# Second phase's weight pieces in another order, their source words fetched in two halves; layer-0 matrix summed in place

## The edit

The seven pieces of a strip are made in the order B11, B21, T3, B22, T1, T2, T4 in place of B11, T3, B22, T1, B21, T2, T4. The words n11 and n21 (one DMA) are now fetched again after the second piece, and n12 and n22 (another DMA) after the fourth; before, both were fetched after the fifth. The last combination (T4 = n21 - e2) has a tile of its own, e3, and is made in `make_next`; before, it overwrote e1 after the fourth piece. Beside it, the layer-0 matrix is summed with the identity in place (the tile wc is gone, and the load of the next matrix waits for the low part of the one before), and w_tops has 8 columns instead of 128.

```diff
--- before.py
+++ after.py
@@ -77,7 +77,6 @@
         gated_parts = sb("gated_parts", [P, 2, 2, P], F16)
         gated = sb("gated", [P, P], F32)
         wc_in = sb("wc_in", [P, 2, P], F32)
-        wc = sb("wc", [P, P], F32)
         wc_size = sb("wc_size", [P, P], BF16)
         wc_parts = sb("wc_parts", [P, 2, 2, P], F16)
         ident = sb("ident", [P, P], F32)
@@ -85,7 +84,7 @@
         down_row = sb("down_row", [1, P], BF16)
         x_sums = sb("x_sums", [P, 4], F32)
         x_top = sb("x_top", [P, 1], F32)
-        w_tops = sb("w_tops", [P, P], F32)
+        w_tops = sb("w_tops", [P, E], F32)
         w_diag = sb("w_diag", [P, 2], BF16)
         x_most = sb("x_most", [1, 2], F32)
         x_more = sb("x_more", [1, 2], F32)
@@ -154,6 +153,7 @@
         n12, n22 = stage_words[:, 1, 0, :], stage_words[:, 1, 1, :]
         e1 = stage[:, 4 * HN:5 * HN]
         e2 = stage[:, 5 * HN:6 * HN]
+        e3 = sb("e3", [P, HN], F32)[:]
         ring = wall[:, 7 * KH + 3, :].rearrange("p (r h n) -> p r h n", r=2, h=2)
         b_words = wall[:, 0:4, :].bitcast(F32).rearrange("p t n -> p (t n)")
         a_words = wall[:, T4 * KH + 4:T4 * KH + 8, :].bitcast(F32).rearrange("p t n -> p (t n)")
@@ -272,7 +272,7 @@
 
         LATER = 3
         NEXT_BOUNDS, NEXT_PIECES = 8, 7 * 2 * KH
-        NEXT_BLOCKS = [B11, T3, B22, T1, B21, T2, T4]
+        NEXT_BLOCKS = [B11, B21, T3, B22, T1, T2, T4]
 
         def piece_of(p, i):
             n = (p - LATER) * TICKS + i
@@ -281,10 +281,10 @@
         @block.sync
         def _(sp):
             def load_matrix(b):
-                if b > 1:
-                    sp.wait_ge(wc_made, b - 1)
                 if 1 < b < PLAIN + 2:
                     sp.wait_ge(raw_filled, 4 * (b - 1))
+                elif b >= PLAIN + 2:
+                    sp.wait_ge(wc_low_in, b - 1 - PLAIN)
                 which = sp.value_load(ids[0:1, 0, b:b + 1], min_val=0, max_val=S - 1)
                 sp.dma_start(wc_in[:, b % 2, :], w0[bass.ds(which, 1), :, :].rearrange("a c t -> (a c) t")
                              ).then_inc(matrix_loaded[b % 2], 16)
@@ -500,22 +500,20 @@
                 pool.wait_ge(next_low_in, n + 1)
                 pool.dma_start(w_spill[NEXT_BLOCKS[what], k].rearrange("p (h n) -> p h n", h=2)
                                [:, :, half * HN:(half + 1) * HN], ring[:, n % 2]).then_inc(next_stored[n % 2], 16)
-                if what == 4 and s + 1 < 2 * KH:
-                    load_next(s + 1)
-
-            def load_next(s):
+                if what in (1, 3) and s + 1 < 2 * KH:
+                    load_next(s + 1, what // 2)
+
+            def load_next(s, o):
                 k, half = divmod(s, 2)
                 if s == 0:
                     pool.wait_ge(next_bound_in, NEXT_BOUNDS)
-                else:
-                    pool.wait_ge(next_made, 2 * s)
-                for o in range(2):
-                    pool.dma_start(stage_words[:, o], wT_dram[:, 2 * o + 1, k:K:KH, half * HN:(half + 1) * HN]
-                                   ).then_inc(next_in, 16)
+                pool.dma_start(stage_words[:, o], wT_dram[:, 2 * o + 1, k:K:KH, half * HN:(half + 1) * HN]
+                               ).then_inc(next_in, 16)
 
             for n in range(NEXT_BOUNDS):
                 load_bound(n)
-            load_next(0)
+            load_next(0, 0)
+            load_next(0, 1)
             for n in range(NEXT_PIECES):
                 store_piece(n)
 
@@ -666,12 +664,12 @@
                     pe.wait_ge(w_pow_in, n)
                 if gated_before:
                     pe.wait_ge(gated_low_in, gated_before)
-                nc.tensor.transpose(turned, w_tops[:], ident[:]).then_inc(w_turned, 1)
+                nc.tensor.transpose(turned[0:E], w_tops[:], ident[:]).then_inc(w_turned, 1)
 
             def spread_w(n):
                 width = 2 if n == 0 else 1
                 pe.wait_ge(w_diag_in, n + 1)
-                nc.tensor.matmul(spread[:, 0:width], ones[:], w_diag[:, 0:width], start=True, stop=True
+                nc.tensor.matmul(spread[:, 0:width], ones[0:E], w_diag[0:E, 0:width], start=True, stop=True
                                  ).then_inc(w_spread, 1)
 
             pe.wait_ge(consts_made, 3)
@@ -951,7 +949,7 @@
                                          scale=w_scale[:, W0:W0 + 1]).then_inc(w_high_in, 1)
 
             def source_of(n):
-                return [n11, n12, n22, e1, n21, e2, e1][n % 7]
+                return [n11, n21, n12, n22, e1, e2, e3][n % 7]
 
             def next_bound(n):
                 act.wait_ge(next_in, 16 * (n + 1))
@@ -964,7 +962,7 @@
                 s, what = divmod(n, 7)
                 if n == 0:
                     act.wait_ge(w_scale_in, 4)
-                act.wait_ge(next_made, 2 * s + (2 if what == 6 else 1))
+                act.wait_ge(next_made, s + 1)
                 if n >= 2:
                     act.wait_ge(next_stored[n % 2], 16 * (n // 2))
                 nc.scalar.activation(ring[:, n % 2, 0, :], source_of(n), ACT.Copy, scale=w_scale[:, W1:W1 + 1]
@@ -1189,11 +1187,11 @@
                 dve.wait_ge(matrix_loaded[b % 2], 16 * (b // 2) + 16)
                 if b > PLAIN:
                     dve.wait_ge(wc_low_in, b - PLAIN)
-                nc.vector.tensor_tensor(wc[:], wc_in[:, b % 2, :], ident[:], ALU.add).then_inc(wc_made, 1)
+                nc.vector.tensor_tensor(wc_in[:, b % 2, :], wc_in[:, b % 2, :], ident[:], ALU.add).then_inc(wc_made, 1)
                 dve.wait_ge(wc_made, b + 1)
                 if b > 1:
                     dve.wait_ge(raw_filled, 4 * (b - 1))
-                nc.vector.tensor_scalar(wc_parts[:, b % 2, 0, :], wc[:], x_scale[:, 1:2], None, ALU.mult
+                nc.vector.tensor_scalar(wc_parts[:, b % 2, 0, :], wc_in[:, b % 2, :], x_scale[:, 1:2], None, ALU.mult
                                         ).then_inc(wc_high_in, 1)
                 for i in range(4):
                     dve.wait_ge(x_high_in, 4 * (b - PLAIN) + i + 1)
@@ -1201,7 +1199,7 @@
                                                    ALU.mult, ALU.subtract).then_inc(x_low_in, 1)
                     if i == 0:
                         dve.wait_ge(wc_high_in, b + 1 - PLAIN)
-                        nc.vector.scalar_tensor_tensor(wc_parts[:, b % 2, 1, :], wc[:], x_scale[:, 1:2],
+                        nc.vector.scalar_tensor_tensor(wc_parts[:, b % 2, 1, :], wc_in[:, b % 2, :], x_scale[:, 1:2],
                                                        wc_parts[:, b % 2, 0, :], ALU.mult, ALU.subtract
                                                        ).then_inc(wc_low_in, 1)
 
@@ -1215,9 +1213,9 @@
 
             def join_w(n, c, width):
                 dve.wait_ge(w_turned, n + 1)
-                step(nc.vector.tensor_reduce(w_most[:], turned, AX.X, ALU.max), w_step)
-                power(w_most[:], w_step)
-                nc.vector.tensor_scalar(w_diag[:, 0:width], ident[:, c:c + width], w_most[:], None, ALU.mult
+                step(nc.vector.tensor_reduce(w_most[0:E], turned[0:E], AX.X, ALU.max), w_step)
+                power(w_most[0:E], w_step)
+                nc.vector.tensor_scalar(w_diag[0:E, 0:width], ident[0:E, c:c + width], w_most[0:E], None, ALU.mult
                                         ).then_inc(w_diag_in, 1)
 
             def take_w(n, c, width):
@@ -1386,7 +1384,8 @@
                     step(nc.vector.tensor_tensor(n22[:, at], n22[:, at], ident[:], ALU.add), w_step)
                 step(nc.vector.tensor_tensor(e1, n12, n11, ALU.subtract), w_step)
                 nc.vector.tensor_tensor(n12, n22, n12, ALU.subtract)
-                nc.vector.tensor_tensor(e2, n22, e1, ALU.subtract).then_inc(next_made, 1)
+                step(nc.vector.tensor_tensor(e2, n22, e1, ALU.subtract), w_step)
+                nc.vector.tensor_tensor(e3, n21, e2, ALU.subtract).then_inc(next_made, 1)
 
             def tick(p, i):
                 n = piece_of(p, i)
@@ -1396,10 +1395,6 @@
                 dve.wait_ge(next_high_in, n + 1)
                 nc.vector.scalar_tensor_tensor(ring[:, n % 2, 1, :], source_of(n), w_scale[:, W1:W1 + 1],
                                                ring[:, n % 2, 0, :], ALU.mult, ALU.subtract).then_inc(next_low_in, 1)
-                if what == 3:
-                    dve.wait_ge(next_made, 2 * s + 1)
-                    dve.wait_ge(next_low_in, n + 1)
-                    nc.vector.tensor_tensor(e1, n21, e2, ALU.subtract).then_inc(next_made, 1)
                 if what == 6 and s + 1 < 2 * KH:
                     make_next(s + 1)
 
```

## What the kernel has to compute

```python
def layer0(x, condition, weights):
    return jnp.einsum('bct,bcd->bdt', x, weights[condition])

def layer1(x, language_ids, W, Wr, A, B):
    base = jnp.einsum('btd,od->bto', x, W)
    logits = jnp.einsum('btd,ed->bte', x, Wr) + 5.0 * one_hot(language_ids, 8)[:, None]
    topw, topi = jax.lax.top_k(logits, 2)
    weights = jax.nn.softmax(topw, axis=-1)
    gates = jnp.sum(one_hot(topi, 8) * weights[..., None], axis=-2)
    h = jnp.einsum('btd,erd->bter', x, A)
    return base + 2.0 * jnp.einsum('bter,bte,eor->bto', h, gates, B)

x = x + layer0(x, itok_B_0_15, L0_cond_weights)
x = x + layer1(x, itok_B_0_7, L1_cond_W, L1_cond_Wr, L1_cond_A, L1_cond_B)
```

## The kernel as it stood

| what | value |
|---|---|
| time, median of 3 runs | 1550.6 us (1549.33 to 1554.04) |
| profiled execution, its own time | 1551.86 us |
| span of its trace | 1550.1 us |
| TensorE (PE) matmul busy | 1471.4 us (95%) |
| TensorE weight load (PEld) busy | 763.8 us (49%) |
| VectorE (DVE) busy | 684.1 us (44%) |
| ScalarE (ACT) busy | 560.1 us (36%) |
| GpSimd (POOL) busy | 106.8 us (7%) |
| granted TensorE clock, mean | 0.979 of full speed |

### Its profile

The page is one execution under the profiler, slowest core; times in us unless marked ns, Lnnn a source line. Parts: engine busy times, 40 slices in busy tenths (PEclk is TensorE's granted clock), DMA queues, the critical chain, the costliest instruction groups (busy, mean ns, idle before and its releaser), DMA issues.

```text
span 1550.1 us, 22745 instructions
## 1 busy us (share of the span) xinstructions
PE 1471.4 (95%) x8904; PEld 763.8 (49%) x8904; DVE 684.1 (44%) x1558; ACT 560.1 (36%) x1013; POOL 106.8 (7%) x161
## 2 busy tenths in 40 slices
PE   3488999999999999999999999999999999999999
PEld 2245555555655565555555544444444444444444
DVE  4986668757876886677777510000000000000000
ACT  5576765546554656455565310000000000000000
POOL 0000000112111111111111000000000000000000
PEclk8699999999999999999999999999999999999999
DMA  9036666445455545554554294444444333343430
GB/s 335 25 104 204 233 209 226 153 150 194 162 175 177 203 152 169 170 189 147 170 193 145 88 342 158 125 125 126 125 126 125 125 125 124 124 125 125 125 124 36
DMA packets 89547, 242.47 MB, mean 156 GB/s; under 512 B 10306, under 2 KB 18242, under 8 KB 89186
## 3 DMA queue, kind: packets, MB, share of 16 engines
q1 hardware_dynamic: 79282, 209.50, 40.0%
q0 software_dynamic: 10160, 31.53, 6.6%
HBM read 135.74 MB, written 105.25 MB: 155 GB/s over the span
## 4 chain that ended last, share of the span: by engine, by line
PE 57%; DVE 2%; DMA 1%; issue 0%; ACT 0%; SPq 0%; POOL 0%; DVEq 0%; ACTq 0%
PE bank_x L631 18%; PE bank_z L631 14%; PE raw L631 10%; PE bank_y L631 7%; PE ps_ra L567 2%; PE raw L549 1%; PE bank_x L585 1%; PE bank_z L585 1%; DMA wall<-wT 1%; PE bank_y L585 1%; PE raw L585 1%; DMA out<-full 1%; DVE x_ring L1200 0%; SPq L325 0%; DVE comb L1306 0%
## 5 line engine op out<-in xcount | busy, mean ns | idle before, releaser
L631 PE MATMUL bank_x<-wall,comb 128*128 128x512 f16 x2304 | 526.8, 384 | 11.5 <-ACT out_sb L919 6.4
L631 PEld LDWEIGHTS bank_x<-wall,comb 128*128 128x128 f16 x2304 | 225.0, 99 | 278.6 <-issue 24.3
L631 PE MATMUL bank_z<-wall,comb 128*128 128x512 f16 x1536 | 343.2, 379 | 1.4 <-DVE comb L1298 1.1
L631 PEld LDWEIGHTS bank_z<-wall,comb 128*128 128x128 f16 x1536 | 149.6, 98 | 179.4 <-DVE comb L1298 1.6
L1357 DVE SCALAR_TENSOR_TENSOR out_sb<-bank_z,back,out_sb 128x512 f32<-128x512 f32 x32 | 23.9, 748 | 429.2 <-PE bank_z L585 429.2
L631 PE MATMUL bank_y<-wall,comb 128*128 128x512 f16 x768 | 177.4, 385 | 0.0
L631 PE MATMUL raw<-wall,comb 128*128 128x512 f16 x768 | 171.0, 379 | 2.4 <-ACT out_sb L914 2.4
L631 PEld LDWEIGHTS raw<-wall,comb 128*128 128x128 f16 x768 | 75.1, 98 | 93.3 <-issue 2.9
L631 PEld LDWEIGHTS bank_y<-wall,comb 128*128 128x128 f16 x768 | 73.8, 99 | 87.2 <-issue 4.5
L567 PE MATMUL ps_ra<-ra_parts,comb 128*128 128x136 f16 x1536 | 100.6, 227 | 12.5 <-DVE comb L1282 6.9
L501 POOL DMA_DIRECT2D w_spill<-wall x112 | 76.1, 682 | 519.5 <-DVE wall L1397 514.4
(11 more groups left out here) (164 smaller groups left out, 1261.5 us busy)
## 6 DMA issues: line engine op xcount, KB each, us to landing
x_spill<-comb SPq DMA_DIRECT2D x105, 512.0 KB, 4.1
comb<-x_spill SPq DMA_DIRECT2D x105, 512.0 KB, 3.5
x_ring<-x SPq DMA_DIRECT2D x64, 512.0 KB, 5.5
out<-out_sb SPq DMA_DIRECT2D x111, 256.0 KB, 4.2
w_spill<-wall POOLq DMA_DIRECT2D x112, 128.0 KB, 2.5
wall<-w_spill SPq DMA_DIRECT2D x7, 2048.0 KB, 10.3
wall<-wT SPq DMA_DIRECT2D x8, 1024.0 KB, 13.6
wall<-wT POOLq DMA_DIRECT2D x8, 1024.0 KB, 6.5
```

The source lines that it names most:

```text
L631: mm = nc.tensor.matmul(into[:], left, tile[:, right * NQ:(right + 1) * NQ], start=(opens and k == 0 and part + right == 0), stop=(k == KH ...
```

## Timing with the edit

New time over old: 0.9943, so faster.

The changed kernel took 1541.41 us (1540.10 to 1545.26) beside 1550.60 (1549.33 to 1554.04) before, each the median of five executions: ratio 0.9943, 95% interval [0.9926, 0.9960], or 9.2 us less in the medians. The profiled execution took 1540.63 us, its span is 1538.7 us.

A forecast was written before the change was run, and what follows sets the result against it. TensorE was taken to bound the kernel where the change acts, 320 to 840 us. Savings of 10.8 us at 323 and 696 and 3 at 621, nothing at 473, made about 14 us less: 1537 us, range 1531 to 1546.

The forecast's parts named there:

- the three gaps: TensorE idle 3.68, 2.98 and 2.73 us after VectorE's waits for words near 323, 621 and 696 us.
- What the early fetch would save: Waits at 323 and 696 us covered whole, 6.4 + 4.4 = 10.8 us; at 621 us, 3 counted.
- What the rest of the change would cost: Fourth combination adds 0.42 us to `make_next`, charged near 621 us only; the rest lies off TensorE's path.
- The gap near 473 us that was forecast to stay: TensorE's 2.20 us gap; ScalarE waits more for `make_next` than for words; nothing counted, at best 3.8 us.
- The parts called neutral: Matrix in place, 8 columns of w_tops, same number of combinations: off TensorE's path, no saving counted.
- The way to the other side: Longer `make_next` and fetches among spills and loads open 3 to 6 us gaps elsewhere: about 1557 us; chance of slower 0.04.

The follow-up runs named there:

- e2: Not a run: a combination of the strip's words, made on VectorE in `make_next` as n22 - e1; the last combination is n21 - e2.
- e3: Not a run: the last combination, n21 - e2, in its own tile; the changed kernel makes it in `make_next`, before it overwrote e1 after the fourth piece.
- e1: Not a run: a combination's tile, subtracted from n22 to give e2; in the kernel before, the last combination overwrote it after the fourth piece.

## Afterwards

### Why the prediction held in direction and range, and where its sum was off

**The main cause.** The kernel became faster because the words of the next strip of W are fetched earlier, so that VectorE no longer waits for them and TensorE, which bounds this stretch, no longer stands behind VectorE. With the changed kernel's fetch put back to its old place and all else of the change kept, the kernel took 1.0031 of the time before [1.0018, 1.0044]; with the early fetch it takes 0.9943 [0.9926, 0.9960]. The fetch alone is thus worth 1 - 0.9943/1.0031 = 0.88%, 13.6 us of 1550.6 (10 to 17 with both intervals). Seven kernels were traced, and the place of the fetch divides them. The stretches between landmarks that hold the three gaps, near 328, 626 and 701 us, take 37.35 to 41.11, 21.67 to 22.12 and 38.62 to 40.25 us in the four kernels with the late fetch, and about 34.05, 18.21 to 18.67 and 34.04 in the three with an earlier one.

**What the early fetch would save: right, its closeness in part luck.** The forecast read three waits of VectorE for words before the change, of 4.81, 2.26 and 3.86 us, took the gaps of TensorE behind them (3.68, 2.98 and 2.73 us) with the slow matmuls that follow a gap, and counted 6.4 + 3 + 4.4 = 13.8 us. Between landmarks around these gaps (TensorE's transposes of the gated rows, one for each batch) the two traces differ by 6.54, 3.36 and 4.58 us, 14.5 in all. After the first gap 15 matmuls had taken 6.09 us, 0.41 each; undisturbed they take 3.40, 0.23 each. So 2.69 us of slow matmuls had come on top of 3.68 us of standing still; a forecast from the three idle times alone would have been 9.4 us. The granted clock from 324 to 340 us was 0.79 in the mean, and 1.00 after the change. The Trainium skill, page "TensorE: Matmul & The Clock Gate", section "What's actually happening", says that the clock is at one of two levels only, 1.2 or 2.4 GHz. The trace agrees: in the slow stretch TensorE loads weights every 0.43 us (at 328.33, 328.76 and 329.19), and undisturbed a matmul takes 0.22 (24 in 5.34 us). How long the lower level lasts differs between traces. In the trace with only the matrix in place the gap near 331 was 3.08 us, and the 15 matmuls behind it took 3.40 us at a granted clock of 1.00. Set against the changed kernel, the three stretches cost 11.4 us there, 13.2 and 16.8 in the other two traces with the late fetch; that the kernel before shows 14.5 beside a forecast of 13.8 is in part luck.

**What the rest of the change would cost: too small. This is the step that failed.** The forecast charged the fourth combination, called e3, which moved into `make_next` and takes 0.42 us, at one gap only: of 2.98 us and an estimated 1.5 of slow clock it counted 3. There it was near, with 3.36 us saved and 1.21 us of the gap left. Everywhere else it put the longer `make_next` at nothing, and it called the rest of the change off TensorE's path. With the late fetch, moving that combination back into the fourth tick took the kernel from 1.0031 to 0.9995 [0.9981, 1.0008] of the time before: its place in `make_next` costs 0.36%, 5.6 us (2.8 to 8.5 with both intervals), as long as the waits for words stand beside it. Four of TensorE's gaps shrink by 0.73, 0.45, 0.50 and 0.12 us, and the two stretches of 15 slow matmuls by 1.16 and 1.20; from the landmark near 268 us to the last the two traces are 5.65 us apart. `make_next` runs 16 times; where TensorE already waits behind it, the added 0.42 us and the wait for its operand lengthen the gap. The shorter slow stretches may be in part that spread between traces; the price itself stands on the two medians.

**What that leaves in the changed kernel.** There the waits for words are gone, but the price is not. The stretches near 285 and 651 us take 34.38 us in the three kernels that make e3 in `make_next`, and 34.04 or 34.05 in the four others; the gap near 473 us is 2.65 or 2.66 us in those three and 2.20 in the four. These three places cost 0.33, 0.33 and 0.45 us. What e3 costs in all was not isolated: the words of n21 are fetched anew after the second piece, so e3 can't be made later without a later fetch, and no such kernel keeps the changed fetch. With both halves fetched after the fourth piece, e3 in the fourth tick instead of in `make_next` takes 0.45 us off each of three gaps, but from the landmark near 268 us to the last the two traces take 621.59 and 621.40 us: behind the shorter gap near 473 the granted clock fell (0.83 in the mean from 470 to 480 us), behind the longer one it stayed at 1.00. In the trace of the changed kernel the gap near 472 us grew from 2.20 to 2.66 us, 1.21 us are left of the one near 620, one of 0.35 us near 744 became one of 1.00 us near 733, and small new ones of 0.18 to 0.44 us stand near 285, 366, 432 and 651. Not all of this is e3: the gap near 432 is also there, with 0.90 us, with the fetch after the fourth piece and e3 in the fourth tick, and is in no trace with the late fetch. From 302 us of the span on, the traces differ by 12.35 us: the 14.5 saved, less 2.1 given back.

**From 12.35 us in the traces to 9.2 in the medians.** 1.35 us were lost ahead of 303 us, before the first of the three gaps, and 0.4 won behind the last landmark, so the spans differ by 11.4 us. The 2.2 us between that and the medians are spread between executions: the interval of the ratio is 6.2 to 11.5 us. How much of the shortfall of 4.4 us against the forecast 13.6 is e3 and how much is that spread stays open. That the fetch alone also comes out at 13.6 us is chance.

**The gap near 473 us that was forecast to stay: right.** It was put down to ScalarE's waiting for `make_next` rather than for the words, and nothing was counted there. It stayed, at 2.66 us, and so did ScalarE's wait for the end of `make_next`, 2.74 us before and 3.20 after.

**The parts called neutral: right for the matrix and w_tops.** With the matrix summed in place and w_tops in 8 columns, and nothing else, the kernel took 1.0004 of the time before [0.9989, 1.0018]. The order of the pieces by itself, with the late fetch and e3 in the fourth tick, is the 0.9995 above. Neither makes anything faster; the order is what lets the words come free earlier.

**The way to the other side: did not win, but was real.** The forecast named the longer `make_next` and fetches landing among the spills as what could make the kernel slower, with 1557 us. The first is the price above; with the late fetch it did make the kernel slower, 1557.35 us beside 1552.47 for the kernel before. The second shows in ScalarE's waits for the stores of pieces: between 200 and 860 us they sum to 6.3 us before, 11.3 in the changed kernel, and 14.7 with both halves fetched together after the fourth piece. There one wait of 1.52 us, for a store issued behind the double fetch, reached TensorE as a gap of 0.87 us. That kernel took 0.9970 [0.9957, 0.9983], which is not clearly less of a gain than with the halves apart; with e3 made in the fourth tick besides, it took 0.9943 [0.9923, 0.9963], as much as the changed kernel gains.

On fetching early: the Trainium skill, page "DMA: Bandwidth & Descriptors", section "Rules for kernel authors", says to issue a DMA early, do compute, and wait on its semaphore late. The trace agrees: the strip near 320 us was ready 9.5 us after its fetch was issued at 313.67 before the change, 4.81 us of it waited for, and not waited for at all with fetches issued at 300.83 and 308.61.

### What to carry to other kernels

Where a staging tile is refilled, let all readers of one transfer's words come early and next to each other, and refill each part as soon as it is free; the test is whether the engine in front of the bound one still shows a DMA as what ended its idle time. Price such a wait by the gap on the bound engine plus the slow matmuls behind it, read from landmarks on both sides of the gap, and in more than one trace: the gap near 328 us stood in all four traces with the late fetch, the slow matmuls behind it in three (the stretch took 37.35 to 41.11 us). And count what is moved into a block that others wait for at every place where it runs, not once: 0.42 us in `make_next` cost 5.6 us where the gaps were open.

### What the runs showed that was not expected

The profiled executions, one of each kernel, differ by some us at places that the edits hardly touch. From the landmark at 152 us to the next one, near 197, the trace of the kernel before shows 44.31 us, the changed kernel 44.31, the ones with the late fetch and with both halves after the fourth piece 44.31, but the ones with only the matrix in place, with e3 in the fourth tick, and with both that and the late fetch 47.46, 47.10 and 46.93. From the last landmark to the end the first four take 651.4, 651.0, 651.3 and 650.9 us, and the other three 653.9, 653.6 and 652.1. In these last three traces the granted clock of TensorE was 0.83 in the mean from 150 to 170 us, in the other four 1.00; the gap of TensorE near 151 us was 2.86 to 3.32 us in the three and 1.65 to 2.20 in the four. The gaps inside the stretch sum to 2.1 us in the four and 2.3 in the three, so nearly all of the 2.6 to 3.2 us is slow matmuls. The length of a gap does not settle whether the clock falls: near 473 us it fell behind a gap of 2.20 us (0.89 in the mean from 470 to 485 us in the kernel before) and stayed at 1.00 behind one of 2.65 with both halves after the fourth piece. What else sets it wasn't tried. So a span alone can mislead by about 5 us here (the kernel with e3 in the fourth tick has a span of 1546.7 us with a median time of 1545.25), and differences under that were read between landmarks, or from medians with their intervals.
